# Normalising attention output in rows by DMA in place of transposes, and stacking four head pairs per DMA

### Which function is being tuned?

```
h = layernorm(x) * (1 + ca) + sa
q, k, v = split(h @ Wqkv)                       # 16 heads of 16
logits = q k^T / sqrt(16) + slope * (j - i)     # masked to j <= i
out = softmax(logits) @ v                       # (512, 256) per batch
x = x + ga * (out @ Wout)
...                                             # then a gated FFN on x
```

### What does the change do?

The `ones` move between the values (even columns values, odd columns ones), so that in the bank every even row is a value and every odd row a sum. DMAs take the even rows of `o_sum` to `attn` (channels on partitions, tokens along the free axis) and one sum row per head, spread over partitions, to `sums`. VectorE inverts `sums`; the inverses go to DRAM and come back broadcast to 16 rows per head; VectorE multiplies, ScalarE rounds, VectorE takes the rest. The transposes of sums and values (`transpose_values`) and of the output (`transpose_attn`) are gone, and the order of uses of the two `misc` banks changes with them. The columns of the query and key weights are permuted ahead of the kernel, so that one DMA of 256 KB stacks four head pairs.

```diff
-MISC_BEFORE = (0, 3, 5, 7)
-MT, OT = 0, 1
-XT, WO = (2, 4), (3, 5)
-QK = (2, 3)
-VP, AT = (2, 5), (3, 4)
-MISC_PER_BATCH = 10
+MT = (0, 5, 8, 11)
+XT, WO = (1, 3), (2, 4)
+QK = ((6, 7), (9, 10))
+VP = (12, 13)
+MISC_PER_BATCH = 7
...
+            def take_values(n, g):
+
+                k, rows_ = g // 2, slice(64 * (g % 2), 64 * (g % 2) + 64)
+                sp.wait_ge(osum_ok, GROUPS * n + g + 1)
+                wait(sp, attn_ok, KC * (n - 1) + k + 1)
+                sp.dma_start(sums[k][rows_, :], o_sum[g % 2][1:P:32, :]).then_inc(taken[g], 16)
+                sp.dma_start(attn[k][rows_, 0, :], o_sum[g % 2][0:P:2, :]).then_inc(taken[g], 16)
+
+            def spread_inverses(n, k):
+
+                inverses = io["inverses"][k]
+                sp.wait_ge(recip_ok, KC * n + k + 1)
+                sp.dma_start(inverses, sums[k][:, :]).then_inc(inverse_out[k], 16)
+                sp.wait_ge(inverse_out[k], 16 * (n + 1))
+                sp.dma_start(attn[k][:, 1, :], inverses.unsqueeze(1).to_broadcast([PAIRS, HD, T])).then_inc(inverse_in[k], 16)
...
+                if there(b - 1):
+                    take_values(b - 1, 1)
                 n = b - 2
                 if there(n):
-                    sp.wait_ge(misc_ok[WO[1] % 2], misc_uses_before(b, 0, WO[1]) + 1)
+                    sp.wait_ge(misc_ok[WO[1] % 2], misc_uses_before(b, WO[1]) + 1)
                     sp.dma_start(x1_d[n], res[par][:, :, :]).then_inc(x1_out[par], 16)
+                if there(b - 1):
+                    spread_inverses(b - 1, 0)
+                for tile in range(2):
+                    if there(b - 1):
+                        take_values(b - 1, 2 + tile)
+                    n = b + 1
+                    if there(n):
+                        q = (par + 1) % 2
+
+                        wait(sp, ex_ps, GROUPS * UNITS * (n - 1))
+                        for order in QK[tile]:
+                            sp.wait_ge(misc_ok[order % 2], misc_uses_before(b, order) + 1)
+                        for st, hi, lo, lo_row in ((q_st, "q_hi", "q_lo", 1), (k_st, "k_hi", "k_lo", 2)):
+                            for row in range(3):
+                                src = dense[lo if row == lo_row else hi]
+                                sp.dma_start(st[q][row:P:4, 4 * tile:4 * tile + 4, :].bitcast(F32),
+                                             src[:, tile, :].bitcast(F32)).then_inc(stacked[tile], 16)
+                if there(b - 1):
+                    spread_inverses(b - 1, 1)
+                if there(b):
+                    take_values(b, 0)
...
             def round_attn(n, k):
 
-                act.wait_ge(at_ps, KC * n + k + 1)
+                act.wait_ge(norm_ok, KC * n + k + 1)
                 wait(act, wo_ps, 2 * n)
-                act.activation(attn_hi[k], misc[AT[k] % 2][:, :], ACT.Copy).then_inc(athi_ok, 1)
+                act.activation(attn_hi[k], attn[k][:, 0, :], ACT.Copy).then_inc(athi_ok, 1)
...
-                        if s == 3 and u in (5, 9) and there(b - 1):
-                            round_attn(b - 1, 0 if u == 5 else 1)
+                        if s in (0, 2) and u == 0 and there(b - 2 + s // 2):
+                            round_attn(b - 2 + s // 2, 1 - s // 2)
...
-                            wait(act, ot_ps, n_pv - 1)
+                            before = b + v - (vg < 2)
+                            if there(before):
+                                act.wait_ge(taken[(vg + 2) % GROUPS], 32 * (before + 1))
                             act.activation(o_sum[vg % 2][:, :], pv_bank[:, :], ACT.Copy).then_inc(osum_ok, 1)
...
+            def invert_sums(n, k):
+
+                for g in (2 * k, 2 * k + 1):
+                    dve.wait_ge(taken[g], 32 * (n + 1))
+                dve.reciprocal(sums[k][:, :], sums[k][:, :]).then_inc(recip_ok, 1)
+
+            def normalise_values(n, k):
+
+                dve.wait_ge(inverse_in[k], 16 * (n + 1))
+                dve.tensor_tensor(attn[k][:, 0, :], attn[k][:, 0, :], attn[k][:, 1, :], ALU.mult).then_inc(norm_ok, 1)
+
+            def rest_of_values(n, k):
+
+                dve.wait_ge(athi_ok, KC * n + k + 1)
+                wait(dve, wo_ps, 2 * n)
+                dve.tensor_tensor(attn_lo[k], attn[k][:, 0, :], attn_hi[k].bitcast(F32), ALU.subtract).then_inc(attn_ok, 1)
...
+                        if s in (1, 3) and u == 2 and there(b - 1):
+                            invert_sums(b - 1, s // 2)
+                        if s in (1, 3) and u == 8 and there(b - 1):
+                            normalise_values(b - 1, s // 2)
+                        if s in (0, 2) and u == 2 and there(b - 2 + s // 2):
+                            rest_of_values(b - 2 + s // 2, 1 - s // 2)
...
-            def transpose_values(bank, n, g):
-                pe.wait_ge(osum_ok, GROUPS * n + g + 1)
-                for i in range(NT):
-                    ins = pe.transpose(bank[:, P * i:P * i + P], o_sum[g % 2][:, P * i:P * i + P], ident[:, :])
-                ins.then_inc(ot_ps, 1)
...
-            def transpose_attn(bank, b, q, k):
...
+def pairs_interleaved(w):
+
+    w = np.array(w)
+    qk = w[:, 0:2 * C].reshape(C, 4, 4, 32)
+    w[:, 0:2 * C] = qk.transpose(0, 1, 3, 2).reshape(C, 2 * C)
+    return w
```

More of the change, by code:

```diff
@@ L57, in wait_apart, with misc_uses_before @@
     eng.sem_inc(passed, 1)
-def misc_uses_before(b, slot, order):
-    return (b + 1) * MISC_PER_BATCH + MISC_BEFORE[slot] + order // 2
+def misc_uses_before(b, order):
+    return (b + 1) * MISC_PER_BATCH + order // 2
 def unit_of(b, s, u):
@@ L124, in attention_phase @@
     o_sum = [sb(f"o_sum{i}", [P, T]) for i in range(2)]
-    recip = sb("recip", [P, 16])
-    attn = [sb(f"attn{i}", [P, NT, C]) for i in range(2)]
+    sums = [sb(f"sums{k}", [P, 32]) for k in range(KC)]
+    attn = [sb(f"attn{k}", [P, 2, T]) for k in range(KC)]
     attn_hi_all, attn_lo_all = sb("attn_hi", [P, KC * T], F32R), sb("attn_lo", [P, KC * T], F32R)
@@ L152, in attention_phase @@
         sem(n) for n in ("stats_ok", "aggr_ok", "var_ok", "rstd_ok", "mmr_ok", "xhat_ok"))
-    xt_ps, qk_ps, v_ps, mx_ps, ex_ps, pv_ps, ot_ps, mt_ps, at_ps, wo_ps = (
-        sem(n) for n in ("xt_ps", "qk_ps", "v_ps", "mx_ps", "ex_ps", "pv_ps", "ot_ps", "mt_ps", "at_ps", "wo_ps"))
+    xt_ps, qk_ps, v_ps, mx_ps, ex_ps, pv_ps, mt_ps, wo_ps = (
+        sem(n) for n in ("xt_ps", "qk_ps", "v_ps", "mx_ps", "ex_ps", "pv_ps", "mt_ps", "wo_ps"))
+    taken = [sem(f"taken{g}") for g in range(GROUPS)]
+    inverse_out, inverse_in = ([sem(f"inverse_{a}{k}") for k in range(KC)] for a in ("out", "in"))
+    norm_ok, attn_ok = sem("norm_ok"), sem("attn_ok")
     hi_ok, exp_ok, osum_ok = sem("hi_ok"), sem("exp_ok"), sem("osum_ok")
@@ L172, in iterations @@
             body(b, b // 2, b % 2)
-    mask_in = attn[0][:, 1:NT, :].rearrange("p t c -> p (t c)")[:, 0:MASK_COLS]
-    c_t, e_t, d_t, silu = (attn[0][:, 0, 64 * i:64 * i + KC * NB].rearrange("p (k b) -> p k b", k=KC) for i in range(4))
+    staged = attn[0][:, :, :].rearrange("p a t -> p (a t)")
+    mask_in = staged[:, C:C + MASK_COLS]
+    c_t, e_t, d_t, silu = (staged[:, 64 * i:64 * i + KC * NB].rearrange("p (k b) -> p k b", k=KC) for i in range(4))
     w_mod = probs[0][:, 0:6, :].rearrange("p u n -> p (u n)").rearrange("p (k n) -> p k n", k=KC)
@@ L181, in attention_phase @@
            probs[1][:, 4:6, :].rearrange("p u n -> p (u n)"), probs[1][:, 6:8, :].rearrange("p u n -> p (u n)")]
-    over = attn[1][:, :, :].rearrange("p t c -> p (t c)")
+    over = attn[1][:, :, :].rearrange("p a t -> p (a t)")
     under = probs[0][:, 6:8, :].rearrange("p u n -> p (u n)")
@@ L315, in body @@
                     if there(b + m):
-                        pool.wait_ge(misc_ok[0], misc_uses_before(b, s, MT) + 1)
+                        pool.wait_ge(misc_ok[MT[s] % 2], misc_uses_before(b, MT[s]) + 1)
                         wait_apart(pool, ex_ps, GROUPS * UNITS * (b + m - 1), passed[0])
@@ L371, in round_qk @@
                 if j == 0:
-                    wait(act, stacked[tile], 24 * 16 * n)
-                act.activation(dense["k_hi" if j else "q_hi"][:, tile, :], misc[QK[j] % 2][:, :], ACT.Copy).then_inc(hi_ok, 1)
+                    wait(act, stacked[tile], 6 * 16 * n)
+                act.activation(dense["k_hi" if j else "q_hi"][:, tile, :], misc[QK[tile][j] % 2][:, :], ACT.Copy).then_inc(hi_ok, 1)
             def round_attn(n, k):
-                act.wait_ge(at_ps, KC * n + k + 1)
+                act.wait_ge(norm_ok, KC * n + k + 1)
                 wait(act, wo_ps, 2 * n)
-                act.activation(attn_hi[k], misc[AT[k] % 2][:, :], ACT.Copy).then_inc(athi_ok, 1)
+                act.activation(attn_hi[k], attn[k][:, 0, :], ACT.Copy).then_inc(athi_ok, 1)
             def copy_values(n, j):
@@ L388, in copy_values @@
                 for t in range(2):
-                    ins = act.activation(v_ones[n % 2][:, 2 * j + t, :, 0:HD],
```

(58 more changed lines are left out.)

### What does the profiler show before the change?

How to read it: one execution, slowest core, us unless ns; L and a number is a source line. 1 busy time by engine, 2 the same in 40 slices (tenths; PEclk the granted TensorE clock), 3 DMA queues, 4 the chain that set the end, 5 groups by cost and what they waited for, 6 DMA issues and landing times. The chain is left out here.

```text
span 2402.3 us, 60998 instructions
## 1 busy us (share of the span) xinstructions
PE 2269.7 (94%) x23622; PEld 1650.3 (69%) x23622; DVE 1699.2 (71%) x4089; ACT 1634.5 (68%) x2958; POOL 865.0 (36%) x1013
## 2 busy tenths in 40 slices
PE   4899999999999999999999999994899999999997
PEld 2566666666666666666666666663699999999996
DVE  4677777777777777777777777763777777777764
ACT  3466676667666676667666766662788888888873
POOL 2122232223222222223222322222566666666643
PEclk8799999999999999999999999997899999999999
DMA  6333334333433333333433343323233233333221
GB/s 217 96 91 98 101 102 114 92 101 101 115 93 100 103 104 105 97 103 102 113 93 102 99 120 88 93 72 116 82 91 91 89 98 95 95 92 91 70 60 47
DMA packets 202835, 236.08 MB, mean 98 GB/s; under 512 B 38290, under 2 KB 146322, under 8 KB 202292
## 3 DMA queue, kind: packets, MB, share of 16 engines
q1 hardware_dynamic: 193348, 227.71, 34.3%
q0 software_dynamic: 9200, 4.47, 0.8%
HBM read 92.33 MB, written 35.85 MB: 53 GB/s over the span
## 5 line engine op out<-in xcount | busy, mean ns | idle before, releaser
L423 ACT ACTIVATE probs<-ex_bank 128x512 f32<-128x512 f32 x1280 | 701.2, 595 | 354.7 <-PE ex_bank L687 350.6
L659 PE MATMUL mx_bank<-k_st,q_st 63*128 63x256 f32 (+2 forms) x2048 | 585.7, 373 | 17.9 <-DMA k_st<-dense_k_lo 8.0
L674 PE MATMUL ex_bank<-q_st,k_st 64*128 64x256 f32 (+2 forms) x2048 | 575.8, 370 | 16.4 <-ACT probs L423 15.6
L659 PEld LDWEIGHTS mx_bank<-k_st,q_st 63*128 63x128 f32 x2048 | 307.8, 187 | 182.9 <-issue 65.4
L320 POOL DMA_DIRECT2D q_st<-neg_max x256 | 141.7, 557 | 749.0 <-PE ex_bank L687 631.8
L552 DVE TENSOR_REDUCE row_max<-mx_bank 128x1 f32<-128x512 f32 x512 | 331.2, 684 | 83.5 <-PE mx_bank L687 82.0
L780 PE MATMUL pv_bank<-probs,v_ones 128*32 128x512 f32 (+3 forms) x4096 | 328.5, 439 | 0.3 <-ACT probs L423 0.3
L1177 DVE SCALAR_TENSOR_TENSOR f_ulo<-ut_ps,gain,f_uhi 128x512 fp32r<-128x512 f32 x256 | 192.1, 751 | 192.7 <-ACT f_uhi L1046 192.6
L674 PEld LDWEIGHTS ex_bank<-q_st,k_st 64*128 64x128 f32 x2048 | 299.3, 186 | 41.9 <-ACT probs L423 35.5
L555 DVE TENSOR_REDUCE row_max<-mx_bank 128x1 f32<-128x384 f32 x512 | 280.6, 548 | 0.0
L687 PE MATMUL mx_bank<-masks 64*128 64x64 bf16 (+1 forms) x3584 | 278.5, 197 | 0.0
(11 more groups left out here) (158 smaller groups left out, 4947.4 us busy)
## 6 DMA issues: line engine op xcount, KB each, us to landing
q_st<-dense_q_hi SPq DMA_DIRECT2D x512, 64.0 KB, 2.1
k_st<-dense_k_hi SPq DMA_DIRECT2D x512, 64.0 KB, 2.1
x<-in_x SPq DMA_DIRECT2D x32, 512.0 KB, 4.9
q_st<-dense_q_lo SPq DMA_DIRECT2D x256, 64.0 KB, 2.1
k_st<-dense_k_lo SPq DMA_DIRECT2D x256, 64.0 KB, 2.1
res<-in_x SPq DMA_DIRECT2D x32, 512.0 KB, 4.3
x_rows<-res SPq DMA_DIRECT2D x32, 512.0 KB, 3.7
f_x<-x_rows SPq DMA_DIRECT2D x32, 512.0 KB, 3.8
```

Source lines behind the costliest of these rows:

```text
L423: act.activation(probs[g % 2][:, u, :], ex_bank[u % 2][:, :], ACT.Exp).then_inc(exp_ok, 1)
L659: pe.matmul(bank[:, at:at + keys], q_st[q][rows, pair, P * block_:P * block_ + P], k_st[q][rows, pair, 0:keys], start=(half == 0), stop=False)
L674: pe.matmul(bank[:, at:at + T - first], k_st[q][rows, pair, P * keys:P * keys + P], q_st[q][rows, pair, first:T], start=(half == 0), stop= ...
```

### How fast was the old version?

| | |
|---|---|
| time, median of 3 | 2405.99 us |
| the profiled execution's own time | 2404.12 us |
| its span in the profile | 2402.3 us |
| TensorE busy | 2269.7 us (94%) |
| VectorE busy | 1699.2 us (71%) |
| ScalarE busy | 1634.5 us (68%) |
| DMA, share of 16 engines' span (hardware queue) | 34.3% |
| granted TensorE clock, mean | 0.98 |

### Did it help?

Run time went up by 2.4%.

The changed kernel took 2463.89 us, the median of four runs (2460.61 to 2469.26), against 2405.22 us for the kernel before beside it: a ratio of 1.0243, 95% interval 1.0231 to 1.0255. It is slower by 59 us; 2385 us had been forecast, within 2362 to 2412. The profiled execution took 2460.61 us.

A forecast was written before the change was run, and what follows sets the result against it. TensorE was taken to set the pace, held also by ScalarE's exponentials through two score banks. A net 0.75 us per batch, 24 us over 32 batches, took 2406 to 2382 us; with stalling 2385 us, range 2362 to 2412.

The forecast's parts named there:

- A little stalling: Whole kernel: an allowance on top of the summed 2382 us, which made the forecast 2385 us.
- strongest counter-case: Fourth slot, unit 8: inverses late behind stacking, VectorE waits 3 us, half reaches TensorE; about 2430 us; slower: 0.18.
- The transposes of the sums: Sixteen per batch behind pair 0 of every slot: about 0.3 us freed in the fourth, next to nothing elsewhere.
- 1.2 + 0.3 us per batch: Fourth slot, TensorE: 1.2 us from eight output transposes removed, about 0.3 us from those of the sums.
- 0.5 + 0.25 = 0.75 us per batch: ScalarE's rounding at unit 0, between two awaited exponentials: 0.5 us lost in the first slot, 0.25 us in the third.
- The net of these: Per batch: 1.2 + 0.3 - 0.5 - 0.25 = 0.75 us gained, 24 us over 32 batches.
- 6 us lost at the end, as much gained at the start: Last batch's three DMA steps cost some 6 us; six large stacking DMAs replacing twenty-four at the start gain about that.

### Why was the prediction wrong?

The forecast was 24 us faster by the sum and 2385 us in all; the kernel came out 59 us slower. The main cause of the measured outcome is two new waits that starve TensorE about the border of the fourth and first slots, each made dearer by the fall of TensorE's clock behind it. One is VectorE's wait for the inverses of a batch's second half: with those written and broadcast ahead of the second tile's stacking DMAs, the kernel took 2432.2 us in place of 2463.9, and the wait went from 2.3 us per batch to 0.2. The other is the rounding of the attention output, which stands between two exponentials that TensorE awaits: with it moved behind the exponential of unit 1 and the inverses left where they were, 2434.4 us. Noise does not tell these two apart. With both moved the same change took 2384.5 us, 21 us faster than before. The moves together gain 79.4 us, more than their 61.2 singly, because the first wait hides the second: the gap that the rounding leaves on TensorE shows in 4 of 28 first slots of the changed kernel, and in 27 with the inverses moved. So no fixed share of the 59 us belongs to either.

The lengths of slots below run from one negation of the maxima on VectorE to the next, as averages over 28 batches. Point by point:

- *"A little stalling", 3 us in all.* This is the step that failed. The prediction named the right mechanism as its strongest counter-case (the inverses leave behind 1.5 MB of stacking, VectorE asks for them in order, TensorE waits through the maxima), priced it at 2430 us, and gave slower a chance of 0.18 only. What both moves take away is 79.4 us, where the sum had 3 us for stalling and 24 for the rounding. It never set the length of the chain of DMAs against the time that it had. In one batch of the changed kernel's trace, VectorE asked 6.5 us after the end of the reciprocal, and the chain took 9.7 us: 2.2 until SyncE had issued the stacking ahead, 3.5 until the write had landed, 4.0 for the broadcast. The counter-case's share was too low as well: TensorE waited 34.3 us where VectorE waited 37.8, so nine tenths were passed on, not half.
- *The clock was in no term of the sum.* TensorE was granted 1.00 from 300 to 1500 us before, and 0.97 after, since in most batches one of the new waits is followed by microseconds at 1.2 GHz. With the inverses moved, and four transposes of a constant put where transposes of the sums had stood in the first slot, the clock stayed at 1.00 and the time fell from 2432.2 to 2413.6 us though work was added. The removed transposes had been useful as fill: they stood where TensorE had to wait for ScalarE anyway. The Trainium skill, TensorE: Matmul & The Clock Gate, section Part 1: The HAM clock gate, says that this clock has a half and a full state and that idleness leads back to the half one; the trace agrees, with 1.00 and 0.50 in adjacent stretches, the lower one behind an idle stretch of 1.11 or 2.85 us.
- *The transposes of the sums are worth next to nothing where ScalarE's round trip hides them.* Right: with both moves the second slot stays at 12.00 us and the third goes from 11.67 to 11.57.
- *1.2 + 0.3 us per batch gained by the transposes taken off the fourth slot.* Too much: with both moves the fourth slot goes from 12.06 to 11.19 us, 0.87 us in place of 1.5, and the batch from 48.76 to 47.79.
- *The rounding costs 0.5 + 0.25 = 0.75 us per batch.* Right mechanism, a little small: with the constant transposes in and the clock at full speed, the third and first slots are 12.02 and 13.58 us with the rounding behind unit 0, and 11.57 and 13.03 us behind unit 1, so 1.0 us.
- *The net of these, 0.75 us gained per batch*, is therefore nothing: with the inverses moved and the constant transposes in, a batch takes 48.75 us against 48.76 before, and the kernel 2413.6 us, still 6.8 us slower than the kernel before beside it.
- *6 us lost at the end, as much gained at the start.* From the last negation of the maxima to the end of the trace it is 788.4 us before and 796.4 after, so 8 us lost; the stacking alone, put into the kernel before, gains 3 us.

So 2463.9 us is read as 57.1 us above the 2406.8 that the kernel before took beside the run with the constant transposes: 6.8 us from end, start and a steady state of equal length; 18.6 us for the clock behind the first slot's gap; 31.7 us for the wait on the inverses, with its own clock fall in it. That is one order of taking them apart, not the only one. That the kernel with both moves took 2384.5 us, where 2385 had been forecast, is chance: it no longer pays for the rounding's place, which the sum had charged, and gains less in the fourth slot.

The inverses come late for two reasons that the move takes away together, about equally by the trace: over 28 batches the write is issued a median of 1.2 us after the reciprocal and 0.03 with the move, and it takes 3.2 us until the broadcast is issued and 1.75 with the move. What stays open: whether the write is slow for its place in the queue or for the bytes on the DMA engines; and why the clock falls behind 12 of 27 gaps that look alike.

### What carries over to other kernels?

Before taking small work off a busy engine, look for what that engine waits for next: here work that stood inside another engine's round trip was free, and its removal left a gap. A chain of dependent DMAs put in front of an in-order engine needs its whole length, issue to landing for each step and what is queued ahead of it, set against the time to the instruction that asks; issue the short and urgent ones ahead of the bulk. An operation moved to a less busy engine can cost by the place it takes there: this rounding cost 1.0 us per batch more behind unit 0 than behind unit 1. And where two waits stand close together, one can hide the other, so that removing one alone pays back less than its length.

### What did the runs show of the hardware?

- In the kernel with the inverses alone moved, a gap of 1.11 us on TensorE at the start of the first slot, in a phase where it is otherwise hardly idle, was followed in 12 of 28 batches by a fall of the granted clock to 0.50 and a slot of 14.6 to 14.96 us in place of 13.6. With four constant transposes put ahead of it, which left 0.93 us of it, this happened in none of 28. In both kernels a gap of 0.62 us at the start of the third slot was followed by no fall.
- DMAs of 256 KB move the same bytes in denser bursts: 346 GB/s in a stretch of 3 us, where those of 64 KB, issued 0.64 us apart, gave 99 over a stretch of 29 us. What is issued behind such a burst is late: a 16 KB write took a median of 3.2 us over 28 batches until the DMA that waits for it was issued, and 1.75 us when issued ahead of the burst. The Trainium skill, DMA: Bandwidth & Descriptors, section Two DMAs through the same engine are not ordered, says that within one queue of one DMA engine descriptors start in order; the two times agree with that, though no run here separates starting from moving the bytes.
